# Node stages in turns of four tiles, and where the segment matrix is written, in a four-layer graph network

**Profile.** One profiled execution on the slowest core, in us unless ns is written; L12 is line 12 of the kernel. 1 busy time (PEld: TensorE's weight loads), 2 busy tenths in 40 slices (PEclk: granted clock), 3 DMA queues, 4 the chain that ended last, 5 costly groups with the idle time before them and its releaser, 6 DMA issues. The chain is left out here.

```text
span 12544.7 us, 219917 instructions
## 1 busy us (share of the span) xinstructions
PE 8201.4 (65%) x42112; PEld 6615.0 (53%) x42112; DVE 7703.6 (61%) x26282; ACT 4496.8 (36%) x12497; POOL 8342.2 (66%) x8824
## 2 busy tenths in 40 slices
PE   4444444644444447778777778888888876555556
PEld 3333333433333333677767766666666665555555
DVE  4666666556666667788888867555555564444444
ACT  2555555545555552555555534111111120000001
POOL 2777777367777760777777733777777617777774
PEclk6555555555555555899999977777777767777776
DMA  4111111111111113555555511333333332222222
GB/s 90 28 28 28 28 28 28 22 35 28 28 28 28 28 26 121 157 158 159 159 158 159 147 51 53 107 102 102 105 102 102 91 88 52 52 52 52 52 52 71
DMA packets 936311, 937.18 MB, mean 75 GB/s; under 512 B 346062, under 2 KB 760179, under 8 KB 922360
## 3 DMA queue, kind: packets, MB, share of 16 engines
q0 software_dynamic: 292864, 549.20, 18.3%
q1 hardware_dynamic: 636020, 380.04, 10.4%
q10 hardware_dynamic: 6912, 3.42, 0.2%
HBM read 844.58 MB, written 88.15 MB: 74 GB/s over the span
## 5 line engine op out<-in xcount | busy, mean ns | idle before, releaser
L1128 POOL DMA_INDIRECT rows<-table,idx x3328 | 3230.6, 971 | 1444.5 <-issue 902.7
L1301 PE MATMUL window<-hot,rows 128*66 128x128 f32 x6656 | 1736.4, 429 | 806.5 <-ACT hot L1276 423.2
L1114 POOL DMA_INDIRECT rows<-kv_rows,idx x1664 | 1654.2, 994 | 861.7 <-issue 475.1
L1128 POOL DMA_INDIRECT rows<-h_rows,idx x1664 | 1603.1, 963 | 810.5 <-issue 476.0
L1128 POOL DMA_INDIRECT rows<-zs_rows,idx x1664 | 1634.1, 982 | 518.0 <-issue 497.0
L1301 PEld LDWEIGHTS window<-hot,rows 128*66 128x66 f32 x6656 | 1267.2, 226 | 1010.7 <-DVE acc L1211 938.8
L1190 DVE SCALAR_TENSOR_TENSOR picked<-consts,local,acc 128x128 f32<-128x128 f32 x3328 | 1132.5, 345 | 880.9 <-issue 865.1
L1276 ACT ACTIVATE hot<-hot,weight,minus 128x128 f32<-128x128 f32 x3328 | 1369.8, 482 | 382.0 <-DVE rescale L1251 361.3
L2389 PE MATMUL window<-hot,rows 128*128 128x128 f32 x3328 | 911.9, 367 | 894.2 <-DMA rows<-h_rows,idx 771.0
L2372 DVE TENSOR_TENSOR acc<-acc,window 128x256 f32 x1664 | 701.7, 422 | 1138.3 <-PE window L2390 1064.6
L1269 ACT ACTIVATE hot<-consts,local 128x128 f32<-128x128 f32 x3328 | 1052.6, 386 | 773.1 <-PE window L1301 773.1
(11 more groups left out here) (238 smaller groups left out, 15704.3 us busy)
## 6 DMA issues: line engine op xcount, KB each, us to landing
q_win<-q_rows SPq DMA_DIRECT2D x1664, 64.0 KB
start<-start_row SPq DMA_DIRECT2D x104, 1024.0 KB
rows<-table,idx POOLq DMA_INDIRECT x3328
rows<-kv_rows,idx POOLq DMA_INDIRECT x1664
rows<-zs_rows,idx POOLq DMA_INDIRECT x1664
rows<-h_rows,idx POOLq DMA_INDIRECT x1664
x<-xn SPq DMA_DIRECT2D x300, 62.5 KB
x<-x SPq DMA_DIRECT2D x300, 62.5 KB
```

Of the source, the lines that this page charges most:

```text
L1114: pool.indirect_dma_start(out=rows[slot][:, k, :], out_offset=None, in_=table[:, :], in_offset=bass.IndirectOffsetOnAxis(ap=idx[slot][:, k ...
L1128: pool.indirect_dma_start(out=rows[slot][:, k, :], out_offset=None, in_=table[:, :], in_offset=bass.IndirectOffsetOnAxis(ap=idx[:, g * G + ...
L1301: nc.tensor.matmul(window[0:ROW1, k % 4, 0:P], rows[before][:, k, :], hot[k // QUAD % 2][:, k % QUAD, :], start=True, stop=True).then_inc( ...
```

**Starting point.**

| | before |
|---|---|
| time, median of 3 runs | 12580.91 us |
| the profiled execution's own time | 12546.54 us |
| its span | 12544.7 us |
| busy: PE, DVE, ACT, POOL | 8201.4, 7703.6, 4496.8, 8342.2 us |
| mean granted clock of TensorE | 0.684 |
| third node stage, 100 tiles | about 4682 to 5022 us of the span |
| fourth node stage, 100 tiles | about 7200 us to 7850 us of the span |

**Task.**

```python
h = jnp.maximum(_layernorm(x, axis=-1), 0.0)
x = x + _L0_gnn_ref(h, edge_index, ...)      # two gat_conv passes, 128 -> 64 -> 128
h = jnp.maximum(_layernorm(x, axis=-1), 0.0)
x = x + _L1_gnn_ref(h, edge_index, ...)      # transformer_conv, 8 heads
h = jnp.maximum(_layernorm(x, axis=-1), 0.0)
x = x + _L2_gnn_ref(h, edge_weight, ...)     # segment maximum of messages
h = jnp.maximum(_layernorm(x, axis=-1), 0.0)
x = x + _L3_gnn_ref(h, ...)                  # mean over neighbours

def gat_conv(x, src, dst, W, a_src, a_dst, b, n_nodes):
    h = x @ W
    e = leaky_relu((h @ a_src)[src] + (h @ a_dst)[dst], 0.2)
    ex = exp(e - segment_max(e, dst)[dst])
    out = segment_sum((ex / (segment_sum(ex, dst)[dst] + 1e-16))[:, None] * h[src], dst)
    return out + b

# transformer_conv, then the rest of L1
q, k, v = (x @ W + b).reshape(n, 8, 16)      # one weight and bias each
alpha = einsum('ehd,ehd->eh', q[dst], k[src]) / 4
agg = segment_sum(softmax_over_dst(alpha)[:, :, None] * v[src], dst)
conv = agg.reshape(n, 128) + x @ Wskip + bskip
out2 = layer_norm(conv @ Wo + bo + x, g1, b1)
out3 = relu(out2 @ Wf1 + bf1) @ Wf2 + bf2    # 128 -> 512 -> 128
out4 = layer_norm(out3 + out2, g2, b2)
```

**Modification.**

- In the first stage `turn_rows` gives each partition four neighbouring rows, and a tile is every fourth column (`of_tile`). The stage no longer stores `seg_start` nor copies the weights.
- `edges_gat` takes a parameter `first`. Under it the pass copies the weights, and per group of edges writes `seg_start` from `start_row`, DRAM to DRAM. The GAT pass itself reads its starts from `start_row`. Further down in the same function the name `first` is assigned again, to a semaphore.
- The third node stage works in 25 unrolled turns of four tiles. Statistics' roots, reciprocals and bias additions are one operation for four tiles, a class `Rows` does the layer norm, GpSimd adds two of the biases, ReLU and scaling are one operation of ACT, and q and k, v are projected apart.
- The fourth node stage works in the same turns. The eight denominators of a node go through DRAM to be inverted 128 partitions wide, and a matmul repeats them over the features. Projection and feed-forward keep the features on the partitions and the 500 nodes in the columns, with biases added there; sums are turned to rows for the statistics by transposes.

```diff
-    return table[i * TURN:(i + 1) * TURN, :].rearrange("(s p) c -> p s c", p=NT)
+    return table[i * TURN:(i + 1) * TURN, :].rearrange("(p s) c -> p s c", s=WIDE)
+def of_tile(columns, s):
+    return columns[:, s:TURN:WIDE]
...
-sp.dma_start(weight_row[0:E], t["edge_weight"]).then_inc(rest_stored, 16)
-sp.dma_start(weight_row[E:EP].rearrange("(a n) -> a n", a=1), pad_weight[:]).then_inc(rest_stored, 16)
...
-if i in tile_of_turn:
-    c = tile_of_turn[i]
-    sp.wait_ge(group_ready, c // WIDE + 1)
-    sp.dma_start(seg_start[c * P:(c + 1) * P, :, :], spread(start[:, c:c + 1, :], [0, HEADS], [1, P])
-                 ).then_inc(rest_stored, 16)
...
-last = nc.tensor.transpose(turned[i % 2][:, s * NT:(s + 1) * NT], y[i % 2][:, s, :], ident[0:NT, 0:NT])
+last = nc.tensor.transpose(of_tile(turned[i % 2], s), y[i % 2][:, s, :], ident[0:NT, 0:NT])
...
-nc.tensor.matmul(products_of(i % 2)[:, s, :], h_T[i % 2][:, s * NT:(s + 1) * NT], W["to_src"][:], start=True, stop=True)
+nc.tensor.matmul(products_of(i % 2)[:, s, :], of_tile(h_T[i % 2], s), W["to_src"][:], start=True, stop=True)
...
+def statistics(self, dve, n, rows):
+    for s in range(WIDE):
+        last = nc.vector.bn_stats(self.stats[n % 2][:, s, :], rows[:, s, :])
+    last.then_inc(self.stats_ready, 1)
+    dve.wait_ge(self.stats_ready, n + 1)
+    for s in range(WIDE):
+        last = nc.vector.bn_aggr(self.mean_var[n % 2][:, s, :], self.stats[n % 2][:, s, :])
+    last.then_inc(self.var_ready, 1)
+def root(self, act, n):
+    act.wait_ge(self.var_ready, n + 1)
+    nc.scalar.activation(self.std[n % 2][:], self.mean_var[n % 2][:, :, 1], ACT.Sqrt, bias=self.eps[:]).then_inc(self.std_ready, 1)
+def factors(self, dve, n, shift=True):
+    dve.wait_ge(self.std_ready, n + 1)
+    nc.vector.reciprocal(self.rstd[n % 2][:], self.std[n % 2][:]).then_inc(self.rstd_ready, 1)
+    dve.wait_ge(self.rstd_ready, n + 1)
+    if shift:
+        nc.vector.scalar_tensor_tensor(self.shift[n % 2][:], self.mean_var[n % 2][:, :, 0], -1.0, self.rstd[n % 2][:],
+                                       ALU.mult, ALU.mult).then_inc(self.shift_ready, 1)
+def act_scale(self, act, n, to, rows, kind=ACT.Identity):
+    act.wait_ge(self.shift_ready, n + 1)
+    for s in range(WIDE):
+        last = nc.scalar.activation(to[:, s, :], rows[:, s, :], kind,
+                                    bias=self.shift[n % 2][:, s:s + 1], scale=self.rstd[n % 2][:, s:s + 1])
+    return last
...
-def new_x(i, half, chain):
-    for s in HALVES[half]:
-        dve.wait_ge(conv_ready, i * S + s + 1)
-        wait(dve, x_stored[s], i * 16)
-        chain.link(nc.vector.tensor_scalar(rden[s][:], conv_ps[s][:, C_IN:C_IN + 1], EPS_SM, None, ALU.add))
-        chain.link(nc.vector.reciprocal(rden[s][:], rden[s][:]))
-        last = nc.vector.scalar_tensor_tensor(xn[s][:], conv_ps[s][:, 0:C_IN], rden[s][:],
-                                              bias[:], ALU.mult, ALU.add)
-        chain.link(last)
-        dve.wait_ge(x_in[s], i * 16 + 16)
-        chain.link(nc.vector.tensor_tensor(xn[s][:], xn[s][:], x[s][:], ALU.add))
-        norm[s].statistics(chain, xn[s][:]).then_inc(var_ready, 1)
-def scale(i, half, chain):
-    for s in HALVES[half]:
-        dve.wait_ge(std_ready, i * S + s + 1)
-        norm[s].scale(chain, h[s][:], xn[s][:]).then_inc(y_ready, 1)
-def add_bias(i, half):
-    for s in HALVES[half]:
-        dve.wait_ge(projected, i * S + s + 1)
-        wait(dve, stored[s], i * (16 * STORES))
-        nc.vector.tensor_tensor(qkv[s][:], qkv_ps[s][:], b_qkv[:], ALU.add).then_inc(qkv_ready, 1)
...
+def shift_x(n):
+    pool.wait_ge(x_in[n % 3], 16 * (n // 3 + 1))
+    nc.gpsimd.tensor_tensor(x[n % 3][:], x[n % 3][:], over_tiles(bias[:]), ALU.add).then_inc(x_shifted, 1)
+def add_bias(n):
+    pool.wait_ge(q_copied, n + 1)
+    nc.gpsimd.tensor_tensor(q[n % 2][:], q[n % 2][:], over_tiles(b_qkv[:, 0:C_IN]), ALU.add).then_inc(q_ready, 1)
...
+def new_x(n):
+    dve.wait_ge(convolved, n + 1)
+    nc.vector.tensor_scalar(rden[n % 2][:], dens, EPS_SM, None, ALU.add).then_inc(den_ready, 1)
+    dve.wait_ge(den_ready, n + 1)
+    nc.vector.reciprocal(rden[n % 2][:], rden[n % 2][:]).then_inc(rden_ready, 1)
+    dve.wait_ge(rden_ready, n + 1)
+    dve.wait_ge(x_shifted, n + 1)
+    wait(dve, x_stored[n % 3], 16 * (n // 3))
+    wait(dve, y_ready, n - 2)
+    for s in range(WIDE):
+        last = nc.vector.scalar_tensor_tensor(xn[n % 3][:, s, :], conv[s][:, 0:C_IN], rden[n % 2][:, s:s + 1],
+                                              x[n % 3][:, s, :], ALU.mult, ALU.add)
+    last.then_inc(xn_ready, 1)
+    dve.wait_ge(xn_ready, n + 1)
+    norm.statistics(dve, n, xn[n % 3])
+def add_bias(n):
+    wait(dve, kv_stored[n % 2], 16 * (n // 2))
+    for m in range(2):
+        dve.wait_ge(kv_projected, 2 * n + m + 1)
+        nc.vector.tensor_tensor(kv[n % 2][:, 2 * m:2 * m + 2, :], kv_ps[m][0:NT, :, :],
+                                spread(b_qkv[:, C_IN:QKV], [0, 2], [1, 2 * C_IN]), ALU.add).then_inc(kv_ready, 1)
...
+for k in range(-1, TURNS + 1):
+    if there(k + 1):
+        new_x(k + 1)
+        norm.factors(dve, k + 1)
...
+def convolve(n):
+    wait(pe, xn_ready, n)
+    for s in range(WIDE):
+        last = nc.tensor.matmul(conv[s], of_tile(acc[0:ROW1, 0, cols(n)], s), w_gat[:], start=True, stop=True)
+    last.then_inc(convolved, 1)
+def project(n):
+    pe.wait_ge(h_ready, n + 1)
+    for m in range(2):
+        wait(pe, kv_ready, 2 * (n - 1) + m + 1)
+        for s in range(2):
+            last = nc.tensor.matmul(kv_ps[m][0:NT, s, :], of_tile(h_T[n % 2], 2 * m + s), w_qkv[:, C_IN:QKV], start=True, stop=True)
+        last.then_inc(kv_projected, 1)
+    wait(pe, q_copied, n)
+    for s in range(WIDE):
+        last = nc.tensor.matmul(q_ps[0:NT, s, :], of_tile(h_T[n % 2], s), w_qkv[:, 0:C_IN], start=True, stop=True)
+    last.then_inc(q_projected, 1)
+def turn_y(n):
+    pe.wait_ge(y_ready, n + 1)
+    wait(pe, h_ready, n)
+    for s in range(WIDE):
+        last = nc.tensor.transpose(of_tile(h_T_ps, s), y[n % 2][:, s, :], ident[0:NT, 0:NT])
+    last.then_inc(turned, 1)
+for k in range(-1, TURNS + 1):
+    if there(k + 1):
+        convolve(k + 1)
+    if k == 1:
+        pe.wait_ge(weights_ready, 1)
+    if there(k - 1):
+        project(k - 1)
+    if there(k):
+        turn_y(k)
...
-per_row = lambda ap: ap[ds(g * G, G), 0:H, :].rearrange("c h e -> (c h) e")
-sp.dma_start(self.start[slot][:], per_row(seg_start)).then_inc(mine, 16)
-sp.dma_start(self.end[slot][:, 0:P - 1], per_row(seg_start)[:, 1:P]).then_inc(mine, 16)
+rows = chunk_starts(g) if H == 1 else seg_start[ds(g * G, G), :, :].rearrange("c h e -> (c h) e")
+sp.dma_start(self.start[slot][:], rows).then_inc(mine, 16)
+sp.dma_start(self.end[slot][:, 0:P - 1], rows[:, 1:P]).then_inc(mine, 16)
...
-def edges_gat():
+def edges_gat(first):
...
 first, steps = sem(ctx, "first"), sem(ctx, "steps")
...
-groups_loop(sp, lambda g, slot: sm.load(sp, g, slot))
+if first:
+    sp.wait_ge(begun, 1)
+    sp.dma_start(weight_row[0:E], t["edge_weight"]).then_inc(copied, 16)
+    sp.dma_start(weight_row[E:EP].rearrange("(a n) -> a n", a=1), pad_weight[:]).then_inc(copied, 16)
+def body(g, slot):
+    sm.load(sp, g, slot)
+    if first:
+        ap = chunk_starts(g)
+        by_head = bass.AP(ap.tensor, ap.offset, [list(ap.ap[0]), [0, HEADS], list(ap.ap[1])])
+        sp.dma_start(seg_start[ds(g * G, G), :, :], by_head).then_inc(copied, 16)
+groups_loop(sp, body)
+if first:
+    sp.wait_ge(copied, 16 * (2 + NG))
...
+for m in range(PIECES):
+    sp.dma_start(heads_of(den_rows, m), acc[0:HEADS, 1, piece(m)]).then_inc(den_stored[m], 16)
...
+sp.dma_start(dens[:, m, :], den_rows[m]).then_inc(den_in[m], 16)
...
+sp.dma_start(rden_rows[m], dens[:, m, :]).then_inc(rden_stored[m], 16)
...
+sp.dma_start(acc[0:HEADS, 1, piece(m)], heads_of(rden_rows, m)).then_inc(rden_in[m], 16)
...
-nc.gpsimd.tensor_tensor(residual[s][:], n1[s][:], gain1_row[:], ALU.mult).then_inc(residual_scaled, 1)
...
-nc.gpsimd.tensor_tensor(residual[s][:], residual[s][:], shift1_row[:], ALU.add).then_inc(residual_ready, 1)
...
+def new_x(n):
+    pool.wait_ge(xs_ready, n + 1)
+    nc.gpsimd.tensor_tensor(xs[n % 2][:], xs[n % 2][:], over_tiles(gain2), ALU.mult).then_inc(xs_scaled, 1)
+    wait(pool, y_ready, n - 2)
+    wait(pool, x_stored[n % 3], 16 * (n // 3))
+    pool.wait_ge(x_shifted, n + 1)
+    pool.wait_ge(xs_scaled, n + 1)
+    nc.gpsimd.tensor_tensor(xn[n % 3][:], xs[n % 2][:], x[n % 3][:], ALU.add).then_inc(xn_ready, 1)
...
-chain.link(nc.vector.reciprocal(den[s][:], den[s][:]))
-nc.vector.tensor_tensor(conv[s][:], acc[:, 0, ds((i * S + s) * NT, NT)], den[s][:], ALU.mult).then_inc(conv_ready, 1)
...
+nc.vector.tensor_scalar(dens[:, m, :], dens[:, m, :], EPS_SM, None, ALU.add).then_inc(den_ready, 1)
+dve.wait_ge(den_ready, m + 1)
+nc.vector.reciprocal(dens[:, m, :], dens[:, m, :]).then_inc(rden_ready, 1)
...
+def normalise(n):
+    dve.wait_ge(expanded, n + 1)
+    wait(dve, projected, n - 1)
```

(182 more changed lines are left out.)

605 lines of the change are left out of this document (259 added, 346 removed).

**Forecast.** The prediction took TensorE, VectorE close behind, to bind two of three rebuilt stages, transfers the first. Gains of 40 + 70 + 110 less 10 for the GAT passes made 210, near 12,370 us, between 12,260 and 12,470.

**Effect.** Change in run time: -2.4%.

After the change the kernel takes 12277.16 us (median of 8 runs, 12266.0 to 12282.86) against 12581.39 us (median of 8 runs, 12568.42 to 12583.13): a ratio of 0.976, 95% interval 0.9749 to 0.977. That is 304 us less. The two traced executions differ by less, 12544.7 us of span before and 12280.1 us after, 265 us, because the traced execution of the kernel before was itself 35 us faster than its median, and that of the kernel after 5 us slower.

A forecast was written before the change was run, and what follows sets the result against it.

The forecast's parts named there:

- The fourth stage at 19 us a turn, worth 110 us: Fourth node stage: four tiles go from 23.5 us, TensorE's part 19.4, to 19 us a turn, 110 us in all.
- TensorE binds the old fourth stage, with VectorE close behind: Fourth node stage before the change: TensorE busy 41.1 of 50 us and binding, VectorE 37.1, one tile at a time.
- The matmuls over 500 columns: Fourth node stage: feed-forward matmuls run over 500 columns, a gain set against eight more transposes a turn; no separate size.
- VectorE no longer counts: Fourth node stage: with the reciprocal of 926 ns a tile gone, VectorE would no longer matter to the turn.
- The detour of the denominators through DRAM is paid by the old start: Fourth node stage's start: the detour costs nothing extra, since the old start's first 50 us hold little work.
- The third stage worth 70 us, at 10.7 us a turn: Third node stage: turns go from 13.6 to 10.7 us, TensorE's columns staying at 10.2; 70 us with the longer fill.
- The first stage worth 40 us of the 59 us that ACT waited for table stores: First stage: seg_start stores and weight copy leave the table stores' queue, four rows become one piece; 40 of 59 us gained.
- Both GAT passes write the segment matrix, at 5 us each: GAT passes: a semaphore takes the name first, so both write seg_start and copy weights, delaying GpSimd; 5 us lost each.
- Strided tiles might slow TensorE: Rival, third and fourth stages: stride-four columns slow TensorE's loads and writes by half; near 12,680 us; chance of slower 0.03.

**Why the direction held and the gain was half as large again.**

The main cause is the fourth node stage. Four tiles went from 23.3 us to 13.9 us, the stage from 667.7 to 456.4 us: 211 of the 265 us between the two traces. Put back alone into the changed kernel, the old stage took 638.0 us, 182 us more than the new one, and the kernel's ratio to the one before rose from 0.976 to 0.9911, which is 190 us of 12,581. It was slow because VectorE and TensorE held it together, one tile at a time. TensorE waited for VectorE, and it worked at a granted clock of 0.78 to 0.84. The change took from VectorE more than half of its work, and from TensorE its waits and the bias matmuls. TensorE is now busy all of the time at 0.97.

The direction and the plan were right, the sizes were not, and the range from 12,260 to 12,470 us held the result, 12277 us, by 17 us. The fourth stage gave 211 us where 110 were forecast, the first and the third together 71 us where 110 were forecast. These errors partly cancel: had the first and the third stage come as forecast and all else as it did, the kernel would have taken about 12,238 us, outside the range. That it held is in part luck.

What a turn of four tiles cost, from the pace and from busy shares of a window (us):

| fourth stage | turn | TensorE busy | TensorE waits | VectorE busy | clock |
|---|---|---|---|---|---|
| old, in the kernel before | 23.3 | 19.1 | 4.2 | 17.0 | 0.78 |
| old, in the changed kernel | 22.1 | 18.1 | 4.0 | 17.1 | 0.84 |
| old, without the bias matmuls | 21.9 | 16.6 | 5.3 | 17.0 | 0.86 |
| old, without the denominators' reciprocals | 19.3 | 16.2 | 3.1 | 15.0 | 0.87 |
| old, without both | 17.9 | 13.9 | 3.9 | 14.9 | 0.93 |
| new, VectorE given 9.8 us more | 17.3 | 15.8 | 1.4 | 15.7 | 0.90 |
| new, wide matmuls cut in four | 15.1 | 15.1 | 0 | 6.8 | 0.93 |
| new, VectorE given 3.3 us more | 14.7 | 14.0 | 0.6 | 9.9 | 0.95 |
| new | 13.9 | 13.9 | 0 | 6.9 | 0.97 |

Point by point:

- *The fourth stage at 19 us a turn, worth 110 us.* This is the step that was mis-sized. It took TensorE's busy time in the old turn, 19.4 us by its count and 41.12 / 50 x 23.5 = 19.3 us by the rows, as work that the change would barely shorten. But busy time was no fixed amount of work. It fell with the waits and the clock: with the reciprocals gone from VectorE alone, TensorE's own instructions unchanged, its busy time in a turn fell from 18.1 to 16.2 us and its clock rose from 0.84 to 0.87. Without the bias matmuls as well it was 13.9 us at 0.93. The new stage, with other instructions, also shows 13.9 us, at 0.97, and no waits.
- *TensorE binds the old fourth stage, with VectorE close behind.* Half wrong. By the paces in the traces, taking 1.9 us of bias matmuls a turn from TensorE alone gave 0.2 us a turn, taking 3.7 us of reciprocals from VectorE alone gave 2.9 us; by the medians the kernel took 19 and 93 us less, 0.8 and 3.7 us a turn. VectorE's chain came first by either count. Both taken away gave 4.3 us by the trace, more than the sum of the two, as if behind the one stood the other; by the medians it is 129 us against 19 + 93 = 112 us, which the intervals do not tell apart.
- *The matmuls over 500 columns.* They were named as a gain, and they are a small one. Cut back into four pieces each they cost 1.2 us a turn, about 29 us in the stage, and TensorE was still never idle.
- *VectorE no longer counts.* Nearly right: 3.27 us of extra work in each turn lengthened it by 0.7 us. With 9.8 us more it was busy 15.7 us of a turn, near the old 17.1; the turn took 17.3 us, 3.4 us more (4.3 us by the ratios of the timed runs), TensorE waited again and its clock fell to 0.90.
- *The detour of the denominators through DRAM is paid by the old start.* Not so. From the last gather to the first copy of zs the stage took 84.0 us before and takes 112.4 us after, 28 us more, in which the longer filling of the pipeline is included.
- *The third stage worth 70 us, at 10.7 us a turn.* It was worth 44.5 us in the traces. The pace was forecast nearly right, 10.0 us after, but not for the reason given; and the base was wrong. Dividing 340 us by 25 turns gave 13.6 us, but start and end of the stage were in the 340. From the first to the last addition of the q, k, v biases four tiles took 12.0 us. The forecast let TensorE bind the turn with a busy time that stays at 10.2 us. In the running loop it fell from 9.5 to 7.3 us a turn (189.56 of 240 us, 145.75 of 200 us), while the granted clock rose from 0.56 to 0.74: the same error as in the fourth stage, but here waits remained. ACT stands 70.2 of 200 us waiting for stores of h_T, and TensorE 52.7 us for ACT. It was so before as well, and the prediction missed it: in 240 us ACT waited 165.1 us for stores, and TensorE 36.4 us for ACT. So transfers take part in holding this stage's turns; how much, no run isolates.
- *The first stage worth 40 us of the 59 us that ACT waited for table stores.* 26.5 us in the two traces, and about 30 us by the means of all ten (221 to 227 us with the old code, 190 to 197 us with the new). That wait fell from 45.3 to 15.4 us between 60 and 180 us, but ACT then waited 42.3 us instead of 19.2 us for TensorE's products. So the next engine in the chain took part of what the queue freed. DMA share fell there from 0.64 at 109 GB/s to 0.27 at 77 GB/s. A partition's store of four table rows is now one piece of 1056 bytes where it was four of 264. The Trainium skill, "DMA: Bandwidth & Descriptors", section "Specifications", names 512 bytes as the smallest transfer at line rate; the trace agrees in direction, with 77 GB/s at a busy share of 0.27 against 109 GB/s at 0.64, but the removed writes of the segment matrix act in the same stretch, and no run parts the two.
- *Both GAT passes write the segment matrix, at 5 us each.* Not settled. The two passes and the node stage between them took 12.8 us longer in the two traces, but over all traces the means, with the old code and with both writing, differ by 6 us, with a scatter of 7 us among the old and 12 us among the new. With the semaphore renamed, so that only the first pass writes, the second pass took 2116.9 us; with both writing 2118.6 to 2124.3 us, with the old code 2110.8 to 2120.0 us.
- *Strided tiles might slow TensorE.* No run isolates it. In the fourth stage the transposes that write strided columns take 270 to 293 ns where those that wrote contiguous ones took 326 to 384 ns at a lower clock; the new ones that read strided columns take 361 to 417 ns. So the writes do not show the slowing by half that the prediction feared; for the reads these rows have no contiguous counterpart.

On the clock, in the fourth stage: before, TensorE waited 4 us a turn and was granted 0.78 to 0.84 of full speed in the mean; with no wait it got 0.97, and with waits brought back by loading VectorE 0.90. Full speed is 2.4 GHz, so the means are mixtures of the levels 1.2 and 2.4 GHz; stretches of 20 us in the trace after show them pure, 0.50 from 7180 us, where TensorE was busy 4.34 us, and 1.00 from 7220 us, where it was busy throughout. The Trainium skill, "TensorE: Matmul & The Clock Gate", Part 1, says that the gate has only these two states and that recent activity of the engine decides between them; the rows agree as far as they go: with TensorE's instructions unchanged the mean was 0.84 at 4.0 us of waits a turn and 0.87 at 3.1 us in the old stage, and 0.97, 0.95 and 0.90 at 0, 0.6 and 1.4 us in the new. Waits do not tell the whole. With the wide matmuls cut in four TensorE showed no wait and got only 0.93, and in the loop of the third stage its busy share fell from 0.79 to 0.73 while the clock rose from 0.56 to 0.74. No run shows why.

What stays open: how TensorE's busy time of 18.1 us divides between a slower clock and work of its own, beyond the bias matmuls and the 1.2 us of short pieces. The two were not varied apart, and the ends of matmuls in the profile are modelled, so its busy time is no exact measure of work. Between the old stage without both parts (17.9 us) and the new one with its matmuls cut (15.1 us) lie 2.8 us. The 3.9 us of waits for VectorE in the former would cover them, but that is argued from the trace and not from a run. Of the 304 us by the medians, 39 us are not in the two traces. Outside the fourth stage the program took 11,870 to 11,896 us in four traces with the old code and 11,793 to 11,824 us in six with the new: on the mean 79 us of gain and not 53. The old fourth stage alone took 667.7 us in one trace and 638.0 us in another. The split between it and the rest is known only to some 30 us.

**What to carry to other kernels.**

Busy time of TensorE is no floor while the engine waits often: shorten the other engine's chain, and it can fall without one instruction less. Where two engines pass single tiles back and forth, look at both: here the one ahead gave 2.9 us a turn, the other 0.2 us, and both together 4.3 us, by single traces. Check a trace against the median of its kernel before you build on a difference of a few us; one here was 26 us faster than the other three executions. Take the pace of a stage from the first and last repetition of one instruction, not from the stage's length over its turns, and look after each edit of a Python-built kernel whether a parameter's name is still the parameter.

**What the runs showed of the hardware.**

A reciprocal of 128x500 fp32 elements took VectorE 3271 ns and one of 128x125 took 926 ns, about 6.5 to 7.4 ns per column; a multiplication of 128x500, one operand in PSUM, took 675 ns. And one kernel's median was 12536.15, 12547.94 and 12559.59 us on three chips and 12581.39 us beside the result, while its runs on one chip spread over 12 to 34 us; the same code of one stage took 667.7 us at a mean granted clock of 0.78 and 638.0 us at 0.84.
